# First attention's past-tile scores: two wide products instead of three, with one more VectorE addition per head

## Chip, cores and metric

One Trainium2 chip, all 8 cores, one program. Each sequence of 256 tokens is two tiles of 128; each core delivers one tile, and all cores run the same program, in which the first block and the linear attention are computed for two tiles and the last block for one. The metric is the device time in microseconds (us) of the slowest core.

## What is computed

The network is half a feed-forward block, a linear-attention layer, and the same half feed-forward block again, on `x` of 4 x 256 x 256. The change lies in the softmax attention inside the first block. Cut to what matters:

```
q, k, v = h @ wq, h @ wk, h @ wv                        # 16 heads of 128, 256 tokens
scores = einsum('bqhd,bkhd->bhqk', q, k) / sqrt(128)
scores = where(causal, scores, -1e9)
attn   = softmax(scores, axis=-1)
x      = x + einsum('bhqk,bkhd->bqhd', attn, v) @ wo
```

The arithmetic is done in float32 split in two: each operand is a high part (`...h`) and a low part (`...l`, what is left after rounding), and a product of two operands is three products on TensorE: high x high, high x low, low x high. The fourth is left out.

## The kernel before

`L` counts the two blocks (0 and 1). In the first one both token tiles are queries: the past tile (tile 0, called m = 0 in `scores`) sees its own 128 keys, the own tile (tile 1) sees 256 keys. In the second block only the own tile is a query. A head's scores lie in one PSUM bank of 512 columns, `score_bank(g)`, two heads in turn: columns 0 to 127 hold the past tile's scores, 128 to 383 the own tile's, and 384 to 511 are unused. `QKh` and `QKl` hold the head's queries and keys (queries ahead, keys from column `qn` on).

The order of the work is written out by hand for each engine, and engines wait for one another by semaphores. On TensorE a head of the first block is one turn of the loop in `attention` (the figures are matmuls): `transpose_probs(j - 1)` 3, `scores(j)` 6, `project_qk(j + 1)` 12, `context(j - 1)` 5, `project_v` 6, `project_out(j - 2)` 6. Each matmul has its own weight load, which TensorE issues ahead while the matmul before it runs. L1078 is the general helper `product`, L1089 and L1095 are the two lines of `product_beside` (in which one product writes two 128-column regions at once), L1179 the scores, L1190 the transposes, L1223 the output projection.

On VectorE the same turn is, in this order: `masked_scores(j)` (L758: adds the mask, scales and takes the minimum, one instruction for each query tile), `probsT_low(j - 1)` (L783), `normalise(j)` (L770, L775), `qk_low(j + 1)` (L740), `context_low(j - 1)` (L790, L793), `v_low` (L729). In heads 2 and 3 `residual` (L707) stands at the end of the turn. ScalarE makes the exponentials (L530) after `masked_scores`, and the high parts. GpSimd makes the low parts of the weights (L446). `context(j - 1)` on TensorE has three products in its first group: only ahead of the third does it wait for `pt_ready`, which `probsT_low(j - 1)` gives.

The two places of the change, TensorE's `scores` and VectorE's `masked_scores`, are printed here as they stand before.

Of the kernel before, what the change touches and what calls it, by code (L numbers as in the profile page):

```python
# [22 lines left out]
ALU = mybir.AluOpType  # L23
# [4 lines left out]
P = 128  # L28
NB, S, D = 4, 256, 256
TILES, DC = S // P, D // P  # L30
OWN = TILES - 1
# [62 lines left out]
QUERY_TILES = (range(TILES), (OWN,))  # L94
# [83 lines left out]
def program(nc, x_in, att_in, gu_in, dn_in, ln_in, ident_in, mask_in, sums_in, out):  # L178
    ctx = ExitStack()
    with ctx:  # L180
        def sb(name, cols, dt=F32):
            return ctx.enter_context(nc.sbuf_tensor(name, [P, cols], dt))
# [6 lines left out]
        def hl(name, cols):  # L189

            both = sb(name, 2 * cols, F32R)
            return both, both[:, 0:cols], both[:, cols:2 * cols]
# [3 lines left out]
        ring_h, ring_l = sb("ring_h", RING * PIECE, F32R), sb("ring_l", RING * PIECE, F32R)  # L196
        kept_h = sb("kept_h", KEPT_COLS, F32R)
        kept_l = sb("kept_l", KEPT_COLS, F32R)
        _, QKh, QKl = hl("QK", 2 * 512)
        Vh, Vl = sb("Vh", 2 * 512, F32R), sb("Vl", 2 * 512, F32R)  # L200
        PT_both, PTh, PTl = hl("PT", 2 * 384)
        Ch, Cl = sb("Ch", 2 * S, F32R), sb("Cl", 2 * S, F32R)
# [10 lines left out]
        _, GKh, GKl = hl("GK", 2 * D)  # L213
        g_terms = [(GKh, GKl), (PTh, PTl)]

        ident, mask = sb("ident", P), sb("mask", 384)
# [26 lines left out]
        def score_bank(g): return bank[2 + g % 2]  # L243
# [57 lines left out]
        dve_step = sem("dve_step")  # L301
# [366 lines left out]
        def _(dve):  # L668
            v = nc.vector
# [62 lines left out]
            def attention(L):  # L732
                qn, qkn = len(QUERY_TILES[L]) * P, len(QUERY_TILES[L]) * P + S

                def qk_low(j):
                    g = H * L + j
                    a = 512 * (g % 2)
                    dve.wait_ge(qk_hi, g + 1)
                    def less(o, n):
                        return v.tensor_tensor(QKl[:, a + o:a + o + n], qk_bank(g)[:, o:o + n],  # L740
                                               QKh[:, a + o:a + o + n].bitcast(F32), ALU.subtract)
                    if L == 0:
                        less(0, qkn).then_inc(qk_ready, 1)
                    else:
                        q_rest = wrote(less(0, P))
                        less(P, S)
                        dve.wait_ge(dve_step, q_rest)
                        v.tensor_tensor(QKl[:, a:a + P], qk_bank(g)[:, qkn:qkn + P],  # L748
                                        QKl[:, a:a + P].bitcast(F32), ALU.add).then_inc(qk_ready, 1)

                def masked_scores(j):

                    g = H * L + j
                    dve.wait_ge(scores_done, g + 1)
                    def least(t, added):
                        a, b = ((0, P), (P, 384))[t]
                        q = 2 * (g % 2) + t
                        return v.tensor_tensor_reduce(  # L758
                            out=score_bank(g)[:, a:b], in0=score_bank(g)[:, a:b], in1=added[:, a:b],
                            scale=-SCALE, scalar=3.0e38, op0=ALU.add, op1=ALU.min,  # L760
                            accum_out=nmax[:, q:q + 1])
                    for t in QUERY_TILES[L]:
                        last = least(t, mask)
                    last.then_inc(masked, 1)

                def normalise(j):
                    g = H * L + j
                    dve.wait_ge(exp_done, g + 1)
                    q = slice(2 * (g % 2) + QUERY_TILES[L][0], 2 * (g % 2) + TILES)
                    link(v.reciprocal(rinv[:, q], rsum[:, q]))  # L770
                    after(dve, probsT_done, g - 1)
                    for t in QUERY_TILES[L]:
                        a, b = ((0, P), (P, 384))[t]
                        q = 2 * (g % 2) + t
                        last = v.tensor_scalar(probs[g % 2][:, a:b], score_bank(g)[:, a:b],  # L775
                                               rinv[:, q:q + 1], None, ALU.mult)
                    last.then_inc(probs_ready, 1)

                def probsT_low(j):
                    g = H * L + j  # L780
                    a, n = 384 * (g % 2), (qn + P if L == 0 else S)
                    dve.wait_ge(pt_hi, g + 1)
                    v.tensor_tensor(PTl[:, a:a + n], turned[:, 0:n], PTh[:, a:a + n].bitcast(F32),  # L783
                                    ALU.subtract).then_inc(pt_ready, 1)

                def context_low(j):
                    g = H * L + j
                    a = S * (g % 2)
                    dve.wait_ge(ctx_hi, g + 1)
                    link(v.tensor_tensor(Cl[:, a:a + qn], ctx_bank[:, 0:qn], Ch[:, a:a + qn].bitcast(F32),  # L790
                                         ALU.subtract))
                    own = Cl[:, a + qn - P:a + qn]
                    v.tensor_tensor(own, bank[6][:, qn:qn + P], own.bitcast(F32), ALU.add).then_inc(ctx_ready, 1)  # L793

                qk_low(0)
                if L == 0:
                    v_low(L, 0, 0)
                qk_low(1)
                masked_scores(0)
                masked_scores(1)  # L800
                normalise(0)
                v_low(L, 0, 1)
                normalise(1)
                for j in range(1, H + 1):
                    if 2 <= j < H:
                        masked_scores(j)
                    probsT_low(j - 1)
                    if 2 <= j < H:
                        normalise(j)
                    if j + 1 < H:  # L810
                        qk_low(j + 1)
                    if j >= 2:
                        context_low(j - 1)
                    if j + 1 < H and (L, j) != EARLY_V:
                        v_low(L, (j + 1) // 2, (j + 1) % 2)
                    if j == 1:
                        context_low(0)
                    if j in (2, 3) and j - 2 in QUERY_TILES[L]:
                        residual(j - 2)
# [164 lines left out]
            for t in range(TILES):  # L984
                dve.wait_ge(ld_x[t], 16)
                last = v.bn_stats(stats3[:, t, :], cols(X, t))
            link(last)
            for t in range(TILES):
                last = v.bn_aggr(mv3[:, t, :], stats3[:, t, :])
# [10 lines left out]
            for L in range(2):  # L1000
# [8 lines left out]
                n = len(UNITS[L])  # L1009
# [58 lines left out]
        def _(pe):  # L1068
# [14 lines left out]
            def product_beside(o, at, aside, terms, start=True, rest=None):  # L1083


                main = o[:, at:at + P]
                both = o[:, at:aside + P].rearrange("p (k n) -> p k n", n=P)[:, ::(aside - at) // P, :]
                for n, ((sh, sl), moving) in enumerate(terms):
                    nc.tensor.matmul(main, sl, moving[:, 0, :], start=start and n == 0, stop=False,  # L1089
                                     skip_group_check=True)  # L1090
                if rest:
                    pe.wait_ge(*rest)
                for n, ((sh, sl), moving) in enumerate(terms):

                    last = nc.tensor.matmul(both, sh, moving, start=False, stop=n == len(terms) - 1,  # L1095
                                            skip_group_check=True)
                return last

            def beside(both, a):

                return both[:, :].rearrange("p (k n) -> p k n", k=2)[:, :, a:a + P]
# [4 lines left out]
            def part(pair, a, n):  # L1106
                return pair[0][:, a:a + n], pair[1][:, a:a + n]
# [40 lines left out]
            def attention(L):  # L1148
                tiles = QUERY_TILES[L]
                q0, qn = P * tiles[0], P * len(tiles)  # L1150
# [16 lines left out]
                def scores(j):  # L1167
                    g = H * L + j
                    pe.wait_ge(qk_hi, g + 1)
                    after(pe, probs_ready, g - 1)  # L1170
                    qk = (QKh[:, 512 * (g % 2):512 * (g % 2) + 512], QKl[:, 512 * (g % 2):512 * (g % 2) + 512])

                    passes = [(0, 0, m) for m in range(len(tiles))]
                    passes += [(q, 1 - q, m) for m in range(len(tiles)) for q in range(2)]
                    for n, (q, k, m) in enumerate(passes):
                        if n == len(tiles):
                            pe.wait_ge(qk_ready, g + 1)
                        a, keys = ((0, P), (P, S))[tiles[m]]
                        last = nc.tensor.matmul(score_bank(g)[:, a:a + keys], part(qk, P * m, P)[q],  # L1179
                                                part(qk, qn, keys)[k], start=n == 0, stop=q == 1,  # L1180
                                                skip_group_check=True)
                    last.then_inc(scores_done, 1)

                def transpose_probs(j):
# [302 lines left out]
```

## Time and profile before

| what | value |
|---|---|
| time, median of 3 runs | 268.43 us (268.22 to 271.48) |
| the profiled execution | 267.91 us |
| its slowest core (core 6), first to last instruction | 266.1 us |
| spans of the 8 cores | 263.2 to 266.1 us |
| TensorE busy on that core | 253.3 us, 1843 matmuls |
| VectorE busy | 197.8 us, 704 instructions |
| ScalarE busy | 157.9 us |
| GpSimd busy | 171.1 us |

The profile is of one execution; the slowest core's span leaves 1.8 us of the execution's own time outside it. Matmuls overlap each other, so TensorE's busy share is not its utilisation. A number such as L758 is the line of the kernel, and times in a view are counted from the first instruction of the span.

### The profile page before, as it was taken

The numbers are of one execution on the slowest core, as the hardware profiler recorded it, in microseconds if no ns is written. First come the engines' busy times: TensorE is split into PE (matmuls) and PEld (weight loads), VectorE is DVE, ScalarE is ACT, GpSimd is POOL, SyncE is SP. The second block draws the span as 40 slices with busy tenths as digits, with TensorE's granted clock in tenths as the row PEclk, the third lists the DMA queues.
The fourth block names the chain that finished last, engine by engine and source line by source line (L and its number), as shares of the span: only waits on it lengthen the run. The fifth ranks groups of instructions, "written<-read, shape, count | busy, mean of one in ns | idle before, by whom it ended". The sixth has DMA issues, their size and how long they took to land.

```text
span 266.1 us, 5565 instructions; the slowest of 8 cores (263.2 to 266.1 us)
## 1 busy us (share of the span) xinstructions
PE 253.3 (95%) x1843; PEld 231.6 (87%) x1847; DVE 197.8 (74%) x704; ACT 157.9 (59%) x405; POOL 171.1 (64%) x142
## 2 busy tenths in 40 slices
PE   8699999999998989999999998989999999999995
PEld 2397999999997679999999984588999999599995
DVE  4558888787877599555488988668888888578553
ACT  1549868787855467665547724136677776265551
POOL 1637899999965079999415825021999996067550
PEclk9799999999999999999999999999999999999999
DMA  5954558676454136686522330000455435223000
GB/s 129 299 160 134 151 150 227 174 190 175 117 159 127 67 118 154 184 226 171 177 81 80 120 121 0 2 11 28 120 159 160 118 121 154 87 60 118 2 0 20
DMA packets 16011, 32.29 MB, mean 121 GB/s; under 512 B 1904, under 2 KB 2672, under 8 KB 15984
## 3 DMA queue, kind: packets, MB, share of 16 engines
q1 hardware_dynamic: 15264, 31.41, 41.0%
q10 hardware_dynamic: 720, 0.53, 0.7%
q8 instruction: 15, 0.25, 0.4%
q14 instruction: 12, 0.10, 0.1%
HBM read 31.80 MB, written 0.13 MB: 120 GB/s over the span
## 4 chain that ended last, share of the span: by engine, by line
PE 60%; DVE 24%; ACT 7%; DMA 3%; issue 2%; POOL 2%; ACTq 0%; DVEq 0%
PE bank L1078 40%; PE bank L1223 5%; ACT bank L530 4%; PE bank L1179 4%; DVE QK L740 3%; PE bank L1286 3%; DVE work L775 3%; DMA lnw<-ln_dram 3%; PE bank L1118 2%; PE bank L1190 2%; DVE bank L758 2%; DVE Vl L729 2%; DVE Cl L793 2%; PE bank L1095 2%; DVE work L856 2%
## 5 line engine op out<-in xcount | busy, mean ns | idle before, releaser
L446 POOL TENSOR_TENSOR ring_l<-raw,ring_h 128x512 fp32r<-128x512 f32 (+1 forms) x82 | 115.3, 1421 | 56.3 <-ACT ring_h L500 54.8
L500 ACT ACTIVATE ring_h<-raw 128x512 fp32r<-128x512 f32 (+1 forms) x67 | 45.2, 693 | 0.0
L1078 PE MATMUL bank<-ring_h,hT 128*128 128x256 f32 (+1 forms) x200 | 35.9, 301 | 0.0
L530 ACT ACTIVATE bank<-bank,nmax 128x256 f32<-128x256 f32 (+1 forms) x48 | 19.7, 410 | 25.7 <-DVE nmax L758 25.7
L849 DVE SCALAR_TENSOR_TENSOR work<-work,bank 128x192 f32<-128x192 f32 (+2 forms) x54 | 15.7, 332 | 20.3 <-ACT work L585 20.2
L446 POOL TENSOR_TENSOR kept_l<-raw,kept_h 128x768 fp32r<-128x768 f32 (+3 forms) x18 | 29.8, 1663 | 0.7
L1078 PEld LDWEIGHTS bank<-ring_h,hT 128*128 128x128 f32 x200 | 30.2, 189 | 0.0
L1078 PE MATMUL bank<-hT,ring_h 128*128 128x256 f32 x192 | 28.7, 286 | 0.0
L1078 PE MATMUL bank<-kept_h,hT 128*128 128x384 f32 (+3 forms) x144 | 28.2, 317 | 0.0
L1118 PE MATMUL bank<-zeros 128*128 128x512 bf16 x81 | 24.8, 436 | 1.4 <-DVE zeros L982 1.2
L1078 PEld LDWEIGHTS bank<-hT,ring_h 128*128 128x128 f32 x192 | 25.8, 195 | 0.0
L1179 PE MATMUL bank<-QK 128*128 128x128 f32 (+1 forms) x144 | 24.9, 298 | 0.2 <-DVE QK L748 0.2
L1078 PEld LDWEIGHTS bank<-kept_h,hT 128*128 128x128 f32 x144 | 23.5, 188 | 0.0
L740 DVE TENSOR_TENSOR QK<-bank,QK 128x512 fp32r<-128x512 f32 (+2 forms) x48 | 20.7, 460 | 3.3 <-ACT QK L521 3.3
L1078 PE MATMUL bank<-ring_l,hT 128*128 128x256 f32 (+1 forms) x100 | 22.3, 304 | 0.9 <-DVE Vl L729 0.9
L592 ACT ACTIVATE PT<-bank 128x384 fp32r<-128x384 f32 (+1 forms) x27 | 12.6, 466 | 16.9 <-PE bank L1286 16.8
L585 ACT ACTIVATE work<-bank,half_rstd 128x384 f32<-128x384 f32 (+2 forms) x27 | 14.8, 553 | 12.5 <-PE bank L1078 11.4
L441 POOL TENSOR_SCALAR ring_h<-raw 128x512 fp32r<-128x512 f32 x15 | 9.4, 626 | 17.4 <-PE bank L1078 11.2
L775 DVE TENSOR_SCALAR work<-bank,rinv 128x256 f32<-128x256 f32 (+1 forms) x48 | 19.6, 436 | 1.1
L521 ACT ACTIVATE QK<-bank 128x512 fp32r<-128x512 f32 (+1 forms) x32 | 17.4, 544 | 5.1 <-PE bank L1078 5.0
L1078 PE MATMUL bank<-hT,ring_l 128*128 128x256 f32 x96 | 19.9, 288 | 0.0
L758 DVE CUSTOM_DVE_ANT_0 bank<-bank,mask 128x256 f32<-128x256 f32 (+1 forms) x48 | 17.7, 396 | 2.7 <-PE bank L1179 2.6
(161 smaller groups left out, 614.6 us busy)
## 6 DMA issues: line engine op xcount, KB each, us to landing
raw<-att_dram SPq DMA_DIRECT2D x68, 256.0 KB, 3.1
raw<-gu_dram SPq DMA_DIRECT2D x18, 384.0 KB, 3.4
raw<-dn_dram SPq DMA_DIRECT2D x10, 384.0 KB, 3.3
raw<-gu_dram SPq DMA_DIRECT2D x4, 256.0 KB, 3.0
raw<-dn_dram SPq DMA_DIRECT2D x2, 256.0 KB, 3.5
raw<-gu_dram SPq DMA_DIRECT2D x1, 368.0 KB, 3.8
raw<-gu_dram SPq DMA_DIRECT2D x1, 352.0 KB, 6.0
mask<-mask_dram ACTq DMA_DIRECT2D x1, 192.0 KB, 7.7
```

Of the source, the lines that this page charges most:

```text
L446: nc.gpsimd.tensor_tensor(lo, raw_place(n), hi.bitcast(F32), ALU.subtract)\
L500: nc.scalar.activation(place(piece)[0], raw_place(n), ACT.Copy).then_inc(act_rounded, 1)
L521: nc.scalar.activation(QKh[:, 512 * (g % 2):512 * (g % 2) + qkn], qk_bank(g)[:, 0:qkn], ACT.Copy).then_inc(qk_hi, 1)
L530: last = nc.scalar.activation(score_bank(g)[:, a:b], score_bank(g)[:, a:b], ACT.Exp, bias=nmax[:, q:q + 1], scale=-1.0, accum_out=rsum[:, ...
L585: nc.scalar.activation(tanh_t[u % 2][:, 0:width(u)], gate_bank(u), ACT.Tanh, scale=half_rstd[:, t:t + 1])\
L740: return v.tensor_tensor(QKl[:, a + o:a + o + n], qk_bank(g)[:, o:o + n], QKh[:, a + o:a + o + n].bitcast(F32), ALU.subtract)
L758: return v.tensor_tensor_reduce(out=score_bank(g)[:, a:b], in0=score_bank(g)[:, a:b], in1=added[:, a:b], scale=-SCALE, scalar=3.0e38, op0= ...
L775: last = v.tensor_scalar(probs[g % 2][:, a:b], score_bank(g)[:, a:b], rinv[:, q:q + 1], None, ALU.mult)
L849: made = [wrote(v.scalar_tensor_tensor(tanh_t[u % 2][:, o], tanh_t[u % 2][:, o], 1.0, gate_bank(u)[:, o], ALU.add, ALU.mult)) for o in halves]
L1078: last = nc.tensor.matmul(o, a, b, start=start and n == 0, stop=stop and n == len(hi + lo) - 1, skip_group_check=not (start and stop))
L1118: nc.tensor.matmul(idle[:, :], zeros[:, 0:P], zeros[:, :], start=True, stop=True)
L1179: last = nc.tensor.matmul(score_bank(g)[:, a:a + keys], part(qk, P * m, P)[q], part(qk, qn, keys)[k], start=n == 0, stop=q == 1, skip_grou ...
```

## The change

In the first block the past tile's three score products (128 queries by 128 keys: high x high, high x low, low x high) become two. One takes the low queries with the high keys, 128 columns, as before. The other takes the high queries with the high and the low keys side by side, 256 columns, through `product_beside`; it writes high x high into columns 0 to 127 of the bank and high x low into the unused columns 384 to 511. The own tile's three products stay, but they now come first, in a row, and only one product (high x high of the own tile) stands ahead of the wait for the low keys, where two stood. A head of the first block thus has five score products and not six, with the same 1152 columns in all.

VectorE has to add the two regions. A new `tensor_tensor` adds columns 384 to 511 and the past mask into a new buffer in SBUF, `rest_and_mask` (128 columns for each of two heads in turn). Then comes the own tile's reduction, and then the past tile's, which adds `rest` where it added the mask before. So VectorE has one more instruction of 128 x 128 in each head of the first block, ahead of the signal `masked`. In the second block nothing changes: three products and one reduction, as before.

```
-        _, QKh, QKl = hl("QK", 2 * 512)
+        QK_both, QKh, QKl = hl("QK", 2 * 512)
+        rest_and_mask = sb("rest_and_mask", 2 * P)
...
-                            out=score_bank(g)[:, a:b], in0=score_bank(g)[:, a:b], in1=added[:, a:b],
+                            out=score_bank(g)[:, a:b], in0=score_bank(g)[:, a:b], in1=added,
...
-                    for t in QUERY_TILES[L]:
-                        last = least(t, mask)
+                    if L == 0:
+                        rest = rest_and_mask[:, P * (g % 2):P * (g % 2) + P]
+                        rest_masked = wrote(v.tensor_tensor(rest, score_bank(g)[:, 384:512], mask[:, 0:P], ALU.add))
+                    last = least(OWN, mask[:, P:384])
+                    if L == 0:
+                        dve.wait_ge(dve_step, rest_masked)
+                        last = least(0, rest)
                     last.then_inc(masked, 1)
...
-                    passes = [(0, 0, m) for m in range(len(tiles))]
-                    passes += [(q, 1 - q, m) for m in range(len(tiles)) for q in range(2)]
-                    for n, (q, k, m) in enumerate(passes):
-                        if n == len(tiles):
+                    own = P * (len(tiles) - 1)
+                    for q, k in ((0, 0), (0, 1), (1, 0)):
+                        last = nc.tensor.matmul(score_bank(g)[:, P:P + S], part(qk, own, P)[q], part(qk, qn, S)[k],
+                                                start=q == k, stop=q == 1, skip_group_check=True)
+                        if q == k:
                             pe.wait_ge(qk_ready, g + 1)
-                        a, keys = ((0, P), (P, S))[tiles[m]]
-                        last = nc.tensor.matmul(score_bank(g)[:, a:a + keys], part(qk, P * m, P)[q],
-                                                part(qk, qn, keys)[k], start=n == 0, stop=q == 1,
-                                                skip_group_check=True)
+                    if L == 0:
+                        last = product_beside(score_bank(g), 0, P + S,
+                                              [(part(qk, 0, P), beside(QK_both, 512 * (g % 2) + qn))], start=False)
                     last.then_inc(scores_done, 1)
```

## Rows read from the trace of the kernel before

**Rows 1.** The page, busy time of each engine: us, share of the span, instructions
```profile
PE 253.3 (95%) x1843; PEld 231.6 (87%) x1847; DVE 197.8 (74%) x704; ACT 157.9 (59%) x405; POOL 171.1 (64%) x142
```

**Rows 2.** Waits, 15 to 95 us: us in total, times, longest
```profile
POOL ring_l L446 <- ACT ring_h L500: 18.8, 8, 8.0
ACT bank L530 <- DVE nmax L758: 14.5, 15, 1.2
```

**Rows 3.** The chain of waits, 27.8 to 46.5 us: start us, us, what
```profile
27.88 0.33 PE bank L1190 x3
...
32.40 0.33 PE bank L1190 x3
...
36.99 0.33 PE bank L1190 x3
...
41.47 0.33 PE bank L1190 x3
41.79 0.69 PE bank L1179 x6
42.48 1.80 PE bank L1078 x15
44.27 0.06 PE bank L1089
44.34 0.17 PE bank L1095
...
45.94 0.33 PE bank L1190 x3
```

**Rows 4.** VectorE in order of time, 46.1 to 51.6 us
```profile
46.15 0.29 DVE L793 TENSOR_TENSOR Cl<-bank,Cl 128x128 fp32r<-128x128 f32 x1
46.35 0.41 DVE L729 TENSOR_TENSOR Vl<-bank,Vh 128x256 fp32r<-128x256 f32 x1
46.99 0.30 DVE L758 CUSTOM_DVE_ANT_0 bank<-bank,mask 128x128 f32<-128x128 f32 x1 [0.22 <-PE bank L1179]
...
47.59 0.55 DVE L783 TENSOR_TENSOR PT<-bank,PT 128x384 fp32r<-128x384 f32 x1
...
49.58 0.68 DVE L740 TENSOR_TENSOR QK<-bank,QK 128x512 fp32r<-128x512 f32 x1
...
51.46 0.30 DVE L758 CUSTOM_DVE_ANT_0 bank<-bank,mask 128x128 f32<-128x128 f32 x1 [0.21 <-PE bank L1179]
```

**Rows 5.** TensorE's weight loads, 48.42 to 48.46 us: that of context's third product
```profile
48.34 0.19 PEld L1078 LDWEIGHTS bank<-PT,Vh 128*128 128x128 f32 x1
```

**Rows 6.** TensorE, 83.2 to 84.5 us, the last head: a product held up by VectorE
```profile
83.96 0.38 PE L1078 MATMUL bank<-PT,Vh 128*128 128x256 f32 x1 [0.30 <-DVE PT L783]
```

**Rows 7.** VectorE in the same head, 82.1 to 86.2 us
```profile
83.35 0.55 DVE L783 TENSOR_TENSOR PT<-bank,PT 128x384 fp32r<-128x384 f32 x1
```

**Rows 8.** VectorE in order of time, 28.0 to 38.5 us, heads 3 and 4
```profile
29.13 0.30 DVE L758 CUSTOM_DVE_ANT_0 bank<-bank,mask 128x128 f32<-128x128 f32 x1
...
33.29 0.41 DVE L707 TENSOR_SCALAR Y<-X,mv,scales 128x256 f32<-128x256 f32 x1
33.73 0.30 DVE L758 CUSTOM_DVE_ANT_0 bank<-bank,mask 128x128 f32<-128x128 f32 x1
```

**Rows 9.** VectorE in order of time, 17.3 to 25.2 us, heads 0 and 2
```profile
17.97 0.29 DVE L758 CUSTOM_DVE_ANT_0 bank<-bank,mask 128x128 f32<-128x128 f32 x1
...
24.32 0.29 DVE L793 TENSOR_TENSOR Cl<-bank,Cl 128x128 fp32r<-128x128 f32 x1
24.53 0.29 DVE L758 CUSTOM_DVE_ANT_0 bank<-bank,mask 128x128 f32<-128x128 f32 x1
```

**Rows 10.** The chain of waits, 0 to 100 us: heads 0 and 15
```profile
18.05 0.20 DVE bank L758
...
83.53 0.93 ACT bank L530 x4
...
85.47 0.55 PE bank L1190 x3
```

## Prediction

> **What bounds the kernel now.** I read the page first: TensorE is busy 95% of the span and VectorE 74% [rows 1]. Shares are averages, so next the chain of waits in the stretch of the change. From 27.88 us on it stays on TensorE for whole heads: transposes, scores, projections, context, and again [rows 3]. A head lasts (45.94 - 41.47) = 4.47 us. Two earlier ones are longer: 27.88 to 32.40 is 4.52, and 32.40 to 36.99 is 4.59. These two matter below, because they show what happens when VectorE is late. GpSimd, which prepares the weights, is not what TensorE waits for: it waits for ScalarE itself, 18.8 us in all between 15 and 95 us [rows 2]. ScalarE has 14.5 us of waits for the masked scores in the same stretch [rows 2], so it has time and is late only because VectorE is.
>
> So TensorE sets the pace of a head. The question is how much slack VectorE's work has against it. I look for three loops, each of which must fit into one head.
>
> **Loop P, TensorE alone.** Six score products take 0.69 us, 15 products of 256 columns 1.80 us, 0.12 each, and the pair of `product_beside` 0.06 + 0.17 [rows 3]. That the 128-column products are no cheaper in effect is seen by subtraction: 0.69 less 3 x 0.12 leaves 0.33, 0.11 for each of three. After the change a head has 3 x 0.12 + 0.23 = 0.59. It saves 0.10 us, a loop of 4.37.
>
> **Loop V, VectorE's own order.** From one `masked_scores` to the next, without any wait for TensorE. The trace shows it where VectorE was never early: 29.13 to 33.73 is 4.60, with the residual L707 in it, and the instruction after L707 begins 0.44 later [rows 8]. Without L707 the loop is 4.60 - 0.44 = 4.16. In a normal head VectorE therefore idles: the rows show 0.22 us ahead of L758, waiting for the scores [rows 4].
>
> **Loop M, mixed.** `masked_scores(j)` stands ahead of `probsT_low(j - 1)` (L783) in VectorE's queue, and TensorE's third context product waits for the latter. From L758 at 46.99 to the end of L783 at 47.59 + 0.55 = 48.14 is 1.15. How soon TensorE goes on is seen where it really waited: L783 ended at 83.35 + 0.55 = 83.90 and the product stands at 83.96, so 0.06 [rows 6, 7]. It's the weight load that is held, and it is due at 48.34, ahead of its product [rows 5]. From there to the next head's L758 at 51.46 is 3.12 [rows 4]. The loop is 1.15 + 0.06 + 3.12 = 4.33, which leaves a slack of 0.14 in 4.47.
>
> The two long heads check this figure. L758 normally starts 46.99 - 45.94 = 1.05 us after the chain's mark of the transposes. In head 3 it is 29.13 - 27.88 = 1.25, late by 0.20, and the head is 0.05 too long, where 0.20 - 0.14 = 0.06 is expected. In head 4 it is 33.73 - 32.40 = 1.33, late by 0.28, and the head is 0.12 too long, where 0.14 is expected [rows 3, 8]. So the deadline really lies at the weight load.
>
> **The change, part by part.**
> - *One score product fewer*: -0.10 in loop P, and in the TensorE part of loop M.
> - *The new addition on VectorE*, 128 x 128 from PSUM. No row has this instruction; the nearest is L793 (PSUM and SBUF to SBUF, 128 x 128): 0.29 from start to end, but the next instruction starts at 46.35, 0.20 to 0.21 after 46.15 [rows 4]. In L758's own order the pitch counts, since nothing waits for the end of the addition. I take 0.21. The bounds are 0.20 (below nothing is excluded: nothing is taken off this queue) and 0.29 (no overlap). The two reductions only change places, at nothing.
> - *The wait for the addition* ahead of the past tile's reduction: the own tile's reduction, 0.47 long, lies between, so it costs nothing; without that cover it would be 0.08.
> - *The wait for the low keys is one product earlier.* L740 ends at 49.58 + 0.68 = 50.26, 3.27 after L758 [rows 4]; with the addition and the signal it's 3.54. From the second score product's weight load to the next L758 I count 0.80 (0.12 + 0.12 + 0.23 for the products, 0.33 for the load ahead and the result behind them). That loop is 4.34, below the others. No cost.
> - *Queues passed*: nothing is moved on SP, GpSimd or ScalarE. Behind the addition stand L783, L740, L790 and L729; ScalarE's exponentials and TensorE's transposes wait for the first half of that, and both have more than 0.2 us to spare (ScalarE's waits of 14.5 us are about 1 us a head). L783 is the one that doesn't.
> - *Second block*: same products, same reduction; nothing.
>
> With the addition loop V is 4.16 + 0.21 = 4.37, and 4.81 with the residual; loop M is 4.33 + 0.21 - 0.10 = 4.44; loop P is 4.37. **Loop M now sets the pace: 4.44, 0.03 less than today**, and TensorE waits about 0.07 us a head at the third context product.
>
> **The sum.** I follow L758 from head to head.
> - Start: in head 0 L758 is on the chain (18.05) and lies behind VectorE's own L740 [rows 9, 10]; the addition comes ahead of everything after it. +0.21. Head 2's L758 follows L793 without a gap, 24.32 to 24.53 [rows 9], so it goes to 24.74.
> - Heads 3 and 4 have the residual: 24.74 + 2 x 4.81 = 34.36. Before, it was 33.73: +0.63, since VectorE's own order sets both.
> - Heads 5 to 15: 11 x 4.44 = 48.84, so head 15 at 83.20. Before, the same loops give 33.73 + 4.33 (head 5 still follows loop M) + 10 x 4.47 = 82.76. So +0.44.
> - End: after head 15 nothing hides VectorE: reductions, exponentials 0.93, normalising, then the transposes at 85.47 [rows 10]. +0.21.
>
> Together **+0.65 us**. What follows waits for this attention, and nothing in it changes, so it moves by the same amount. The profiled execution would go from 267.91 to 268.6; the median of the runs stands 0.5 above it, so **269.1 us** for 268.43. That is 0.2%, and a change within 2% (5.4 us) is about what a measurement of this kernel can tell from none.
>
> **The rivals.**
> 1. *The deadline is the product and not its weight load*, 0.12 later: loop M is 4.32, and P and V tie at 4.37. Head 15 is at 34.36 + 11 x 4.37 = 82.43, -0.33, and with the end -0.1: 268.3. Against it speak the two long heads, which fit the earlier deadline.
> 2. *TensorE alone counts*: 14 heads by 0.10 are -1.4, with 0.42 for start and end -1.0: 267.4. For it speaks the chain, on TensorE in every head. Against it: VectorE's loop of 4.60 in head 4 cannot be hidden with another 0.21 in it.
> 3. *Slower: VectorE pays the addition's whole duration, 0.29.* Place: ahead of L783 in each head; it decides as soon as loop M passes 4.47, so from 0.24 on. Loop M is 4.52, V with residual 4.89: head 15 at 24.82 + 9.78 + 49.72 = 84.32, +1.56, with the end +1.85: 270.3. Against it: L793 and L729 overlap by 0.09 [rows 4]. The Trainium skill (VectorE: DVE Perf Modes, "The DRAIN you can't avoid") says that a following instruction cannot issue until the pipe has emptied, which is this rival; the rows disagree here, for instructions that don't wait for each other.
> 4. *Slower: TensorE saves nothing*, since the columns stay at 1152. Loop M is 4.54: head 15 at 34.36 + 49.94 = 84.30, +1.54, with the end +1.75: 270.2. The rows speak against it, three 128-column products took 0.33 where their columns at the rate of the 256-column ones would be 0.18 [rows 3]. The Trainium skill (TensorE: Matmul & The Clock Gate, "Back-to-back issue gap") has the isolated gap as N/2.4 + 2.5 ns, and by it a head would save 2.5 ns; the same section adds that weight loads raise it for small N, to about 81 ns at N = 128, and by that (two of 0.081 less one of 0.12) the saving would be 0.04. The trace has 0.11 for such a product.
>
> That the changed kernel doesn't do what it says, for instance that the two-region write is not taken as one product, has no support: L1095 does so in each head.
>
> **How the numbers follow.** Forecast (loop M) 0.50; rival 1 0.15; rival 2 0.13; rival 3 0.10; rival 4 0.07; something else 0.05. The range from 267.6 to 270.4 takes in the forecast, rivals 1, 3 and 4 and leaves 0.18 out; the forecast's own range is 268.6 to 269.6 (the addition between 0.20 and 0.24, 15 times, and 0.2 for the median). None of the cases reaches 5.4 us: faster 0.01, same 0.97, slower 0.02.
>
> **What would show it.** In the profile after: the score products' stretch 0.59 and not 0.69; a new VectorE row of 0.29 with 0.21 to the next; heads 5 to 15 at 4.44; TensorE waits with L783 as releaser in nearly every head, where there are hardly any now; heads 3 and 4 at about 4.8; no gap ahead of L758 in heads 3 and 4 and little (0.07) after; the end of the stretch 0.65 later. It is wrong if heads run at 4.37 (loop M's deadline misread) or at 4.5 and more (the addition costs more than its pitch), or if another wait appears, the one for the low keys above all.

## Result and the profile after

| | before | after |
|---|---|---|
| median of 21 runs each | 268.23 us | 269.47 us |
| after / before | | 1.0036, 95% interval 1.0022 to 1.0051 |
| slowest core's span in the profiled execution | 266.1 us | 267.2 us |
| matmuls on it | 1843 | 1831 |
| VectorE instructions on it | 704 | 720 |

The change makes the kernel 0.36% slower (0.6 to 1.4 us), well inside 2% but clear of no change. The forecast was +0.65 us. VectorE has the 16 additions more; TensorE has 16 products fewer, of which the records show 12, since a few are missing from either trace. The ratio rests on undisturbed executions; the table's medians take in three of after at 281 to 290 us, in which cores of one die had a lower granted clock.

To compare the two traces I use marks, not spans, since cores begin their first head at 15 to 18 us in either kernel. From head 0's first masking instruction to head 15's it was 82.75 - 17.97 = 64.78 us, and from there to the transposes 85.47 - 82.75 = 2.72 [rows 9, 10]. After, VectorE in heads 0, 15 and, between them, TensorE's last transposes:

```profile
17.71 0.28 DVE L765 TENSOR_TENSOR rest_and_mask<-bank,mask 128x128 f32<-128x128 f32 x1
```
```profile
83.63 0.29 DVE L765 TENSOR_TENSOR rest_and_mask<-bank,mask 128x128 f32<-128x128 f32 x1
```
```profile
86.55 0.44 PE L1196 MATMUL bank<-ident,work 128*128 128x128 f32 x2 [0.46 <-DVE work L781]
```

That is 65.92 and 2.92, so +1.14 and +0.20, together 1.34 us. All eight cores show it alike (64.76 to 64.78 before, 65.86 to 65.92 after), and 1.34 lies inside the 0.6 to 1.4 us of the ratio. It is 0.7 above my sum of 0.65, and most of that comes from one place. VectorE in the head where I expected 24.74 + 4.81 = 29.55 for the next masking, times in us from the span's start, duration behind:

```profile
28.51 0.41 DVE L730 TENSOR_TENSOR Vl<-bank,Vh 128x256 fp32r<-128x256 f32 x1
28.84 1.41 DVE L708 TENSOR_SCALAR Y<-X,mv,scales 128x256 f32<-128x256 f32 x1
30.28 0.29 DVE L765 TENSOR_TENSOR rest_and_mask<-bank,mask 128x128 f32<-128x128 f32 x1
...
34.65 0.41 DVE L708 TENSOR_SCALAR Y<-X,mv,scales 128x256 f32<-128x256 f32 x1
35.09 0.29 DVE L765 TENSOR_TENSOR rest_and_mask<-bank,mask 128x128 f32<-128x128 f32 x1
```

The residual's instruction, which was 0.4 us long in both heads, now takes 1.41 in head 3 and 0.41 in head 4. GpSimd in the same stretch (the x2 row is two instructions, of 1.29 and 1.32):

```profile
27.14 1.71 POOL L447 TENSOR_TENSOR kept_l<-raw,kept_h 128x704 fp32r<-128x704 f32 x1
28.81 2.57 POOL L447 TENSOR_TENSOR ring_l<-raw,ring_h 128x512 fp32r<-128x512 f32 x2
```

GpSimd began its next instruction at 28.81, 0.03 ahead of the residual at 28.84, and ended it at 30.10; the residual ended at 30.25. Before, the two met like this:

```profile
28.69 0.40 DVE L707 TENSOR_SCALAR Y<-X,mv,scales 128x256 f32<-128x256 f32 x1
```
```profile
27.20 1.72 POOL L446 TENSOR_TENSOR kept_l<-raw,kept_h 128x704 fp32r<-128x704 f32 x1
28.87 2.63 POOL L446 TENSOR_TENSOR ring_l<-raw,ring_h 128x512 fp32r<-128x512 f32 x2
```

Here the residual began 0.18 ahead of GpSimd's next instruction and took 0.40. Times in two traces can't be compared directly, so I count from head 2's masking (24.53 before, 24.48 after): the residual came at 4.16 before and at 4.36 after, GpSimd's next instruction at 4.34 and 4.33. VectorE had moved by the addition's 0.20 and GpSimd had not. This reads as if VectorE's instruction was held until GpSimd's was over; all eight cores show it (1.41 to 1.43 after, 0.40 to 0.41 before). The experiments test that.

In a steady head the rows look as forecast. VectorE from one addition to the next:

```profile
43.90 0.29 DVE L765 TENSOR_TENSOR rest_and_mask<-bank,mask 128x128 f32<-128x128 f32 x1
44.11 0.42 DVE L759 CUSTOM_DVE_ANT_0 bank<-bank,mask 128x256 f32<-128x256 f32 x1
...
44.70 0.55 DVE L789 TENSOR_TENSOR PT<-bank,PT 128x384 fp32r<-128x384 f32 x1
...
48.31 0.29 DVE L765 TENSOR_TENSOR rest_and_mask<-bank,mask 128x128 f32<-128x128 f32 x1
...
49.10 0.55 DVE L789 TENSOR_TENSOR PT<-bank,PT 128x384 fp32r<-128x384 f32 x1
50.23 0.17 DVE L776 RECIPROCAL rinv<-rsum 128x2 f32<-128x2 f32 x1 [0.57 <-ACT bank L531]
```

The head is 48.31 - 43.90 = 4.41. The addition is 0.29 long and the next instruction begins 0.21 later; L765 to L789 is 0.79 to 0.80, where L758 to L783 was 0.60 [rows 4], so it costs its pitch. And TensorE's third context product, whose weight load stood at 48.34 before with time to spare [rows 5]:

```profile
49.71 0.19 PEld L1084 LDWEIGHTS bank<-PT,Vh 128*128 128x128 f32 x1
```

L789 ends at 49.10 + 0.55 = 49.65, the load starts 0.06 behind it. Here TensorE waits in each head. It is late by 0.05 us: loads follow each other every 0.12, and this one would have been due at 49.66. The list of waits does not show so short a hold in each head (it names L789 for 5 weight loads, and L783 for 3 before); the chain of waits is the clearer view. Where it ran along TensorE before [rows 3], it now runs along VectorE and ScalarE for whole heads:

```profile
43.62 0.33 DVE Vl L730
43.95 0.25 DVE rest_and_mask L765
44.20 0.34 DVE bank L759
...
44.88 0.93 ACT bank L531 x4
...
45.83 0.18 DVE rinv L776
...
46.77 0.60 DVE QK L741
```

ScalarE is in it because VectorE waits 0.57 us in each head for the exponentials before it normalises (the last row above, and the same 0.57 before). So VectorE's "own" loop runs through ScalarE, and an addition ahead of the exponentials is paid there in full. This loop (4.36 by its pitches) and the mixed loop are so near to each other that the chain cannot tell which one sets 4.41. That needs an experiment.

### The profile page after: what moved, and what is told of

Read it like the earlier page. It is cut to its first block, busy times and chain, and to the rows that moved or that the text cites. A ratio compares the mean times of both kernels' runs of the same rounds, so it can differ in the third digit from the quotient of the medians.

```text
span 267.2 us, 5553 instructions; the slowest of 8 cores (264.4 to 267.2 us)
## 1 busy us (share of the span) xinstructions
PE 252.4 (94%) x1831; PEld 230.1 (86%) x1831; DVE 201.4 (75%) x720; ACT 157.0 (59%) x405; POOL 170.7 (64%) x142
## 2 busy tenths in 40 slices
DMA packets 16011, 32.29 MB, mean 121 GB/s; under 512 B 1904, under 2 KB 2672, under 8 KB 15984
## 3 DMA queue, kind: packets, MB, share of 16 engines
q1 hardware_dynamic: 15264, 31.41, 40.2%
## 4 chain that ended last, share of the span: by engine, by line
DVE 41%; PE 37%; ACT 12%; issue 3%; DMA 3%; POOL 2%; ACTq 0%; DVEq 0%
PE bank L1084 27%; ACT bank L531 9%; DVE work L781 6%; DVE QK L741 6%; DVE bank L759 5%; DVE Vl L730 3%; DVE Cl L799 3%; DVE Cl L796 3%; PE bank L1292 3%; DMA lnw<-ln_dram 3%; PE bank L1124 3%; DVE rinv L776 2%; DVE work L862 1%; DVE rest_and_mask L765 1%; DVE nmax L759 1%
## 5 line engine op out<-in xcount | busy, mean ns | idle before, releaser
L1084 PE MATMUL bank<-hT,ring_h 128*128 128x256 f32 x192 | 28.1, 282 | 0.0
L1124 PE MATMUL bank<-zeros 128*128 128x512 bf16 x85 | 25.2, 429 | 1.2 <-DVE zeros L988 1.2
L1084 PEld LDWEIGHTS bank<-hT,ring_h 128*128 128x128 f32 x192 | 25.2, 190 | 0.0
L1181 PE MATMUL bank<-QK 128*128 128x256 f32 x96 | 19.9, 311 | 0.2 <-DVE QK L749 0.2
L862 DVE SCALAR_TENSOR_TENSOR work<-bank,cw,work 128x176 f32<-128x176 f32 (+6 forms) x66 | 19.2, 343 | 0.3
```

The source lines that it names most:

```text
L862: last = v.scalar_tensor_tensor(hid_t[u % 2][:, o], up_bank(u)[:, o], scale, tanh_t[u % 2][:, o], ALU.mult, ALU.mult)
L1084: last = nc.tensor.matmul(o, a, b, start=start and n == 0, stop=stop and n == len(hi + lo) - 1, skip_group_check=not (start and stop))
L1124: nc.tensor.matmul(idle[:, :], zeros[:, 0:P], zeros[:, :], start=True, stop=True)
L1181: last = nc.tensor.matmul(score_bank(g)[:, P:P + S], part(qk, own, P)[q], part(qk, qn, S)[k], start=q == k, stop=q == 1, skip_group_check= ...
```

## Experiments

All timed runs are ratios to the kernel before on the same chip.

**1. The addition alone.** The old six products, with the new addition in front of the reductions (own tile's first); its result isn't used.

```
-                    for t in QUERY_TILES[L]:
-                        last = least(t, mask)
+                    if L == 0:
+                        wrote(v.tensor_tensor(rest_and_mask[...], score_bank(g)[:, 0:P], mask[:, 0:P], ALU.add))
+                    last = least(OWN, mask)
+                    if L == 0:
+                        last = least(0, mask)
```

> The kernel before with the addition alone: six score products as before, and VectorE's new 128x128 addition ahead of the two reductions (own tile's first). Its result is not used, so nothing is left out. From head 0's first masking instruction to head 15's it was 64.8 us before and 65.9 after the change. Theory (mixed loop, deadline at the weight load of context's third product): that loop is 4.33 + 0.20 = 4.53, so heads 5 to 15 run at 4.52 to 4.53, and TensorE waits for L783's like in each; and the first residual instruction, which now comes 0.2 us later, takes 1.4 us and not 0.4 as it did in the changed kernel, because it then begins behind a GpSimd instruction; whole kernel 2.2 to 2.8 us slower than before. Rival 1 (deadline at the product, 0.12 later): heads stay at 4.47. Rival 2 (the long residual comes from the changed products, not from the later start): it takes 0.4 us here, and the kernel is 1.4 to 1.7 slower.

Measured: 1.0087 (1.0057 to 1.0116), +2.3 us; head 0 to 15 67.0 us.

```profile
58.96 0.29 DVE L764 TENSOR_TENSOR rest_and_mask<-bank,mask 128x128 f32<-128x128 f32 x1
...
63.47 0.29 DVE L764 TENSOR_TENSOR rest_and_mask<-bank,mask 128x128 f32<-128x128 f32 x1
```
```profile
30.14 1.42 DVE L708 TENSOR_SCALAR Y<-X,mv,scales 128x256 f32<-128x256 f32 x1
```

Heads run at 63.47 - 58.96 = 4.51, and the residual takes 1.42 with the old products too; it ends at 31.56, 0.15 behind a GpSimd instruction (30.13 to 31.41). Both rivals fall: VectorE's addition lengthens a head by only 0.04 beyond 4.47, but it does lengthen it, and the long residual needs no new products, only VectorE's later start.

**2. The products alone.** The changed kernel without the addition; the past tile's high x low part stays out of its scores.

```
-                        rest_masked = wrote(v.tensor_tensor(rest, score_bank(g)[:, 384:512], mask[:, 0:P], ALU.add))
...
-                        last = least(0, rest)
+                        last = least(0, mask[:, 0:P])
```

> The changed kernel without the addition: five score products, the past tile's high x low part is written and left out of the scores. Theory: loops of 4.37 (TensorE alone), 4.23 (mixed), 4.16 (VectorE); heads 5 to 15 at 4.37, residual 0.4 us long since it starts no later than before; head 0's to head 15's masking 63.7 us; kernel 1.0 to 1.2 us faster than before. Rival (TensorE saves nothing, since the columns stay): heads at 4.47 and the time of before. Rival (whatever starts earlier collides too): a residual of 1.4 us, then the gain is near 0.3.

Measured: 0.9952 (0.9916 to 0.9989), -1.3 us; head 0 to 15 63.7 us, the residuals 0.40 and 0.41. The chain of waits, one head (L1192 are the transposes, L1177, L1091 and L1097 the scores):

```profile
46.23 0.33 PE bank L1192 x3
46.56 0.36 PE bank L1177 x3
46.92 0.06 PE bank L1091
46.98 0.17 PE bank L1097
...
50.60 0.33 PE bank L1192 x3
```

The scores take 0.36 + 0.06 + 0.17 = 0.59 where they took 0.69 [rows 3], and the head is 4.37. TensorE's saving is real: 0.10 a head although the columns stay at 1152. The marks give -1.1 us, as expected, which the interval of the ratio (-2.3 to -0.3 us) takes in.

**3. The residual earlier.** In the changed kernel, one place ahead in VectorE's queue.

```
+                    if j in (2, 3) and j - 2 in QUERY_TILES[L]:
+                        residual(j - 2)
                     if j + 1 < H and (L, j) != EARLY_V:
                         v_low(L, (j + 1) // 2, (j + 1) % 2)
...
-                    if j in (2, 3) and j - 2 in QUERY_TILES[L]:
-                        residual(j - 2)
```

> The changed kernel with the residual's instruction (heads 2 and 3) one place earlier in VectorE's queue, ahead of the low part of the values (L730), so that it starts 0.33 us sooner. Theory (it is held until the GpSimd instruction then running ends, and slips in ahead of the next one if it is already waiting): it ends near 29.2 instead of 30.25 us, so it takes 0.5 to 0.75 us, head 3's addition starts 0.6 to 0.9 us sooner, and the kernel is 0.6 to 0.9 us faster than the changed one, 0.1 to 0.4 slower than the one before. Rival (the length has nothing to do with where GpSimd stands): 1.4 us again and the time of the changed kernel.

Measured: 1.0056 (1.0027 to 1.0086), which doesn't separate it from the changed kernel; the trace does: head 0 to 15 is 65.24 us against 65.92.

```profile
29.50 0.51 DVE L708 TENSOR_SCALAR Y<-X,mv,scales 128x256 f32<-128x256 f32 x1
...
34.41 0.67 DVE L708 TENSOR_SCALAR Y<-X,mv,scales 128x256 f32<-128x256 f32 x1
```
```profile
28.14 1.72 POOL L447 TENSOR_TENSOR kept_l<-raw,kept_h 128x704 fp32r<-128x704 f32 x1
29.81 2.58 POOL L447 TENSOR_TENSOR ring_l<-raw,ring_h 128x512 fp32r<-128x512 f32 x2
33.62 2.60 POOL L447 TENSOR_TENSOR ring_l<-raw,ring_h 128x512 fp32r<-128x512 f32 x2 [1.23 <-ACT ring_h L501]
```

Started 0.33 sooner in its queue, it ends 0.15 after the GpSimd instruction that was running (28.14 + 1.72 = 29.86, and 30.01), and is not held by the next one. The rival, 1.4 us again, falls. In head 4 the earlier place costs: 0.67 where 0.41 had been.

**4. The residual in VectorE's gap,** behind L789, where VectorE waits for the exponentials.

```
                     probsT_low(j - 1)
+                    if j in (2, 3) and j - 2 in QUERY_TILES[L]:
+                        residual(j - 2)
                     if 2 <= j < H:
                         normalise(j)
```

> The changed kernel with the residual's instruction between L789 and the normalising, where VectorE idles 0.57 us behind the exponentials. Theory: even if it has to wait there for the running GpSimd instruction, it ends inside or just behind the gap; heads 3 and 4 run at 4.4 to 4.6 and not 5.80 and 4.81, heads 5 to 15 at 4.41 as in the changed kernel; masking of head 0 to 15 64.1 to 64.4 us; kernel 1.4 to 1.8 us faster than the changed one and 0.3 to 0.8 faster than the one before. Rival (VectorE pays the residual wherever it stands): heads 3 and 4 at 4.8 and no gain but the 1.0 of the collision.

Measured: 1.0002 (0.9983 to 1.0022), so 0.9 us faster than the changed kernel by the ratios and 1.1 by the marks (64.78 us from head 0 to 15), not the 1.4 to 1.8 expected. The first residual fits, the second does not:

```profile
26.50 0.71 DVE L708 TENSOR_SCALAR Y<-X,mv,scales 128x256 f32<-128x256 f32 x1
...
30.95 1.35 DVE L708 TENSOR_SCALAR Y<-X,mv,scales 128x256 f32<-128x256 f32 x1
```
```profile
29.60 2.55 POOL L447 TENSOR_TENSOR ring_l<-raw,ring_h 128x512 fp32r<-128x512 f32 x2
```

The second starts 0.11 behind a GpSimd instruction (30.84 to 32.14) and ends at 32.29, again 0.15 after it. Heads 3 and 4 are 4.44 and 5.08. The total is near what the rival had (a gain of 1.0); what speaks against the rival is head 3, which takes 4.44 with a residual of 0.71 in it, where the rival had 4.8. My "just behind the gap" had counted on a good moment; this is a miss of size, by the same mechanism.

**5. The wait one product later.** In the changed kernel, context's five products in another order.

```
+                        for n, (o, a, b) in enumerate((
+                                (ctx_bank[:, 0:S], v0l, ph), (ctx_bank[:, 0:S], v0h, ph),
+                                (both[:, 0, :], v1l, pt_beside(S)[:, 0, :]), (ctx_bank[:, 0:S], v0h, pl),
+                                (both, v1h, pt_beside(S)))):
+                            if n == 3:
+                                pe.wait_ge(*rest)
```

> The changed kernel with context's wait for VectorE's low part one product later: the order of its five products is changed so that three, not two, stand ahead of the wait (same products, same sums). Theory (the pace of 4.41 comes from that wait): the mixed loop falls by a product's 0.11 to 4.30, below TensorE's 4.37 and VectorE's 4.36, and heads 5 to 15 run at 4.37 to 4.38; the residual's collision in head 3 stays; head 0's to head 15's masking 65.4 to 65.6 us instead of 65.9. Rival (VectorE's own loop sets 4.41): heads stay at 4.41.

Measured: 1.0024 (1.0007 to 1.0042); head 0 to 15 65.4 us. Four heads of VectorE:

```profile
52.13 0.29 DVE L765 TENSOR_TENSOR rest_and_mask<-bank,mask 128x128 f32<-128x128 f32 x1
...
56.50 0.29 DVE L765 TENSOR_TENSOR rest_and_mask<-bank,mask 128x128 f32<-128x128 f32 x1
...
60.87 0.29 DVE L765 TENSOR_TENSOR rest_and_mask<-bank,mask 128x128 f32<-128x128 f32 x1
...
65.25 0.29 DVE L765 TENSOR_TENSOR rest_and_mask<-bank,mask 128x128 f32<-128x128 f32 x1
```

(65.25 - 52.13) / 3 = 4.37. With nothing taken off any engine, the pace falls from 4.41 to that of TensorE alone. So it was the mixed loop that set 4.41, not VectorE's own. The latter is seen in the same run in heads 5 to 8, where VectorE catches up after a long residual and waits for no scores: 4.35 to 4.36.

This run also narrows down when the residual is held:

```profile
28.37 1.50 DVE L708 TENSOR_SCALAR Y<-X,mv,scales 128x256 f32<-128x256 f32 x1
```
```profile
28.41 2.57 POOL L447 TENSOR_TENSOR ring_l<-raw,ring_h 128x512 fp32r<-128x512 f32 x2
```

It begins 0.04 ahead of GpSimd's next instruction and is held all the same, until 0.16 after that one's end at 29.71.

**6. The residuals at the end,** in the changed kernel and, as a control, in the one before. The old place keeps only the second block's.

```
                     probsT_low(j - 1)
+                    if L == 0 and j == H:
+                        for t in QUERY_TILES[L]:
+                            residual(t)
```

> The changed kernel with both residual instructions behind head 15's low part, where VectorE waits for TensorE about 1.1 us and GpSimd is idle. Theory: 0.4 us each, no head holds them; heads 3 and 4 run at 4.41 too; head 0's to head 15's masking 64.1 us; kernel 1.8 us faster than the changed one and 0.5 to 0.8 faster than the one before. Rival (they lengthen the end of the attention by their 0.7): 1.1 faster than the changed one, no better than the one before.

> The kernel before with the same move. Theory: heads 3 and 4 were 0.05 and 0.12 too long, so 0.17 to 0.2 us faster than before, head 0's to head 15's masking 64.55 to 64.6 us. Rival (GpSimd and the residual cost each other more than the rows show): over 0.5 faster.

Measured: 0.9981 (0.9957 to 1.0005) and 1.0002 (0.9983 to 1.0020); head 0 to 15 64.1 and 64.6 us. Both times are as expected in the traces; neither ratio is clear of 1, and a fifth of a microsecond cannot be seen in the runs. The changed kernel, heads 2 to 5:

```profile
25.72 0.28 DVE L765 TENSOR_TENSOR rest_and_mask<-bank,mask 128x128 f32<-128x128 f32 x1
...
30.12 0.29 DVE L765 TENSOR_TENSOR rest_and_mask<-bank,mask 128x128 f32<-128x128 f32 x1
...
34.53 0.29 DVE L765 TENSOR_TENSOR rest_and_mask<-bank,mask 128x128 f32<-128x128 f32 x1
```
```profile
87.60 0.85 DVE L708 TENSOR_SCALAR Y<-X,mv,scales 128x256 f32<-128x256 f32 x2
88.88 0.42 DVE L796 TENSOR_TENSOR Cl<-bank,Ch 128x256 fp32r<-128x256 f32 x1 [0.42 <-ACT Ch L546]
```

Heads 3 and 4 are 4.41 like all others, and at the end both residuals take 0.85 with GpSimd idle and leave 0.42 of VectorE's wait. They still cost a little there: from head 15's first masking instruction to L796 it is 88.88 - 83.10 = 5.78 us, and 5.70 in the changed kernel (5.58 against 5.51 in the kernel before). That is far from the rival's 0.7.

**7. All three.** Experiment 5's order, experiment 6's place, and the addition only in heads 2 to 14: heads 0, 1 and 15, where nothing hides VectorE, keep the six products.

```
+BESIDE = range(2, 15)
...
-                    if L == 0:
+                    if L == 0 and j in BESIDE:
                         rest = rest_and_mask[:, P * (g % 2):P * (g % 2) + P]
```

> The changed kernel with the later wait, the residual at the end, and the old six products without the addition in heads 0, 1 and 15, where nothing hides VectorE's addition. Theory: heads 3 to 14 at 4.37 to 4.38, start and end as before; head 0's to head 15's masking 63.3 to 63.5 us and head 15's masking to the transposes 2.72 as before; 1.3 to 1.5 us faster than before (0.5%). Rival (something else, GpSimd's weights or another wait, becomes the bound at 4.41): 0.7 to 0.9 faster.

Measured: 0.9938 (0.9919 to 0.9957), 1.7 us faster than before (1.2 to 2.2). Head 0 to 15 is 63.45 us (63.45 to 63.47 on the eight cores) and then 2.72 as before, so the marks give 1.3 us, inside the interval. Heads run at 4.35 to 4.38, the last one, which has the old products, at 4.40, and one of them, head 11, at 4.60:

```profile
62.64 0.17 DVE L779 RECIPROCAL rinv<-rsum 128x2 f32<-128x2 f32 x1 [0.57 <-ACT bank L532]
63.08 0.74 DVE L784 TENSOR_SCALAR work<-bank,rinv 128x128 f32<-128x128 f32 x2 [0.28 <-DVE rinv L779]
```

Between these two VectorE lost 0.24 that it loses in no other head. All eight cores lose it at the same head (4.59 to 4.60), so it is no accident of one core. A GpSimd instruction (L443) runs beside it, but in experiment 5 one lies in the same place and the gap is the usual 0.20; what held VectorE is open. It counts in full, since VectorE has no slack left.

## Why the forecast was right, and where it was off

The direction, the range and the three loops held; the sum, 0.65 us, was half of the 1.34 that the traces show. Two terms were off, in opposite directions: one collision of two engines that the forecast did not have (+0.99), and the pace of heads 5 to 15 (-0.30). That the measured median of 269.47 us lies in the forecast's own range of 268.6 to 269.6 is therefore in part luck.

- *Start, +0.21*: right. Head 2's masking came 5.84 to 5.86 us after head 1's and not 5.64 to 5.66, and head 15's transposes 2.92 after its masking and not 2.72, which is the **end, +0.21**, too. Experiment 7, without the addition there, has 2.72 again.
- *One product fewer, -0.10 a head*: right (experiment 2). Rival 4 falls, and rival 2 too: TensorE's saving alone gives its 1.1 us only where VectorE has no addition to make.
- *The addition at its pitch, 0.21*: right, 0.20 to 0.21; rival 3 falls. I had read the Trainium skill's sentence on the pipe (VectorE: DVE Perf Modes, "The DRAIN you can't avoid") as 0.29. The same section adds that an instruction that isn't held starts earlier, and these rows are such a case. The Trainium skill (Vector Engine (DVE) Microarchitecture Reference, section 5.2 "Measured stream behaviour on trn2") has 1.0417 ns a column and about 75 ns an instruction after overlap: 128 columns give an estimate of 0.208 us, and the trace agrees.
- *Heads 5 to 15 at 4.44*: the loop was the right one (experiment 5), its deadline at the weight load too, so rival 1 falls; its size was 4.41, -0.3 us over eleven heads. The addition alone shows the same: 4.51, where the terms give 4.53. The loop's 4.33 is read from rows given to 0.01 us, and before, head 5 went through it in 4.32 (33.73 to 38.05); the addition's pitch was 0.20 and not 0.21. These give 4.42, which is 4.41 as closely as the rows can tell.
- *Heads 3 and 4 at 4.81 each, "+0.63, since VectorE's own order sets both"*: this is **the term that was mis-sized**. They took 5.80 and 4.81, so 0.99 more. I had taken the residual's length from the rows before, as if it were its own. But it depends on where GpSimd stands when VectorE gets to it, and the addition brought VectorE there 0.20 us later, while GpSimd stayed. The forecast's list of queues said that nothing is moved on GpSimd; that holds for order and not for time.

With these two corrections the sum is 0.65 + 0.99 - 0.30 = 1.34, what the marks show. One remark did not hold as it was written: ScalarE's exponentials had no 0.2 us to spare against VectorE, which waits 0.57 for them in each head. The sum was not hurt, since the loop of 4.16 contains that wait and the addition was added to it whole. Of the signs I had named for the profile after, the list of waits failed: it does not name L789 in nearly every head. The wait for the low keys shows once, 0.2 us ahead of a weight load in head 1, and costs nothing: head 1's masking comes 0.91 after head 0's in either kernel. What follows the attention is unchanged: on core 0 it is 263.2 - 86.80 = 176.4 us from VectorE's first instruction behind it (L826) to the end before, and 264.4 - 87.97 = 176.4 after (L832).

## What to carry to other kernels

A product saved on the busiest engine is worth no more than the next loop allows: find each loop that closes once per iteration, with the wait's deadline at the weight load, and check the slack on iterations that were disturbed before. When an instruction is added to a queue, look at what stands later in that queue and shares something with another engine: its length in the old trace is a property of the moment. And leave the fill and the drain of a pipeline as they were when an edit trades throughput for latency.

## What the runs showed of the hardware

- VectorE's residual (float32, all operands in SBUF, 128 x 256) is held until a GpSimd instruction that got ahead of it is over. Its end then lies 0.15 us behind that of the GpSimd instruction: 30.10 and 30.25 (after), 31.41 and 31.56 (experiment 1), 29.86 and 30.01, 34.92 and 35.07 (experiment 3), 27.06 and 27.21, 32.14 and 32.29 (experiment 4), 29.71 and 29.87 (experiment 5); over all cores and cases it is 0.14 to 0.17. Where GpSimd's instruction is about to end, or it is idle, the length is 0.40 to 0.43. What decides is the start against GpSimd's next one, on all eight cores alike: 0.11 to 0.19 us ahead of it gives 0.40 to 0.41 (before, experiment 2), 0.04 to 0.05 ahead gives 1.48 to 1.50 (experiment 5), 0.01 to 0.04 behind it gives 1.40 to 1.45 (after, experiment 1). When the residual gets in, GpSimd pays a little: its next instruction took 1.37 us before, and 1.29 after, where the residual was held. The instructions of VectorE that read PSUM, overlapping the same GpSimd work, kept their lengths (L789 0.55 in each head). The Trainium skill (SBUF — State Buffer, "SBUF: two separate sides") describes an exclusive lock on a port pair shared by the two engines, held for the full instruction, and the trace agrees.
- A two-region product with its regions 384 columns apart costs no more than one with adjacent regions: 0.06 + 0.17 us for the pair in the scores and in context alike.
- A semaphore wait ahead of a matmul is due when its weight load would be issued, 0.12 us before the product itself (the load at 48.34 before, the product at 48.46; after, L789 ends at 49.65 and the load starts at 49.71). Moving the wait behind one more product brought heads from 4.41 to 4.37, where TensorE's own loop took over.
